# PE transposes in place of transposing transfers, refinement pieces between control rounds, and routing inside the iterations of the group in front

## The diff under test

The projection weight is loaded as bf16 and turned on TensorE at the end of attention; the head turns each normed block on TensorE, ScalarE empties it from PSUM, and it is stored turned, so that the loop loads its tokens by plain transfers. The head's projection uses three pairs of PSUM banks in place of four. In the loop, part F goes in steps of two pieces behind single control rounds: block 1 of group g - 2 within part B, block 0 of group g - 1 within part D of block 0. The routing of group g + 1 is done within group g: its tiles ahead of part C, its logits behind it, the turn of the choices between the two halves of part D, the masks in the second half. The halting logits are copied by VectorE, and their sigmoid runs among the sigmoids of the control rounds. `finish` moves between the two halves of `first` and of `second`.

```diff
@@ att_sync, att_gpsimd, att_tensor, att_scalar
-        e.dma_start_transpose(out=projwTv, in_=s_pw).then_inc(sem["d_pwT"], 16)
+        for k in range(8):
+            g.dma_start(out=pwst[:, k * 1024:(k + 1) * 1024], in_=proj_w[k * 128:(k + 1) * 128, :]) \
+                .then_inc(sem["d_pw"], 16)
+        for k in range(8):
...
+            for c in range(8):
+                mm = t.transpose(bank(k % 4).bitcast(BF16)[:, c * 128:(c + 1) * 128],
+                                 pwst[:, k * 1024 + c * 128:k * 1024 + (c + 1) * 128], identb)
+            mm.then_inc(sem["t_pt"], 1)
+        for k in range(8):
+            a.wait_ge(sem["t_pt"], k + 1)
+            a.activation(out=projwTv[:, :, k * 128:(k + 1) * 128],
+                         in_=bank(k % 4).bitcast(BF16).rearrange("p (c n) -> p c n", c=8), func=AF.Copy) \
+                .then_inc(sem["a_pt"], 1)
@@ head_tensor
-            if B >= 4:
-                t.wait_ge(sem["v_p2"], B - 3)
+            if B >= 3:
+                t.wait_ge(sem["v_p2"], B - 2)
...
+            if B >= 3:
+                turn(B - 3)
+        for b in range(13, 16):
+            turn(b)
@@ head_scalar
+    def copy_turned(a, b):
+        a.wait_ge(sem["t_xt"], b + 1)
+        if b >= 2:
+            a.wait_ge(sem["d_st%d" % (b % 2)], 16 * (b // 2))
+        a.activation(out=hxT[b % 2], in_=pt[b % 2], func=AF.Copy).then_inc(sem["a_xt"], 1)
@@ ffn_sync
-            e.dma_start_transpose(out=xfTv, in_=s_xf[g * 256:(g + 1) * 256, :]).then_inc(sem["d_xfT"], 16)
+            for b in range(2):
+                e.dma_start(out=xfTv[:, :, b * 128:(b + 1) * 128],
+                            in_=s_xfT[2 * g + b].rearrange("p (c n) -> p c n", c=8)).then_inc(sem["d_xfT"], 16)
@@ ffn_tensor
         def part_b(g, b):
...
             for k in range(6):
                 control(rnd(g, 0, b, k), k % 3, b, 1 + k // 3)
+
+                if g >= 2 and 6 * b + k < 9:
+                    pieces_f(g - 2, 1, 2 * (6 * b + k), 2)
...
@@ part_d
+                if g >= 1 and b == 0:
+                    pieces_f(g - 1, 0, 2 * k, 2)
+                if g + 1 < NG and b == 1 and 4 <= k < 8:
+                    route_mask(g + 1, k - 4)
...
+        route_tiles(0)
+        route_logits(0)
+        route_turn(0)
+        for i in range(4):
+            route_mask(0, i)
         for g in range(NG):
             part_a(g)
-            if g >= 2:
-                part_f(g - 2, 1)
             if g >= 1:
                 flip_last(g - 1)
             part_b(g, 0)
...
+            if g + 1 < NG:
+                route_tiles(g + 1)
             for name in ("i1", "v1"):
                 t.wait_ge(sem[left(g, name)[0]], left(g, name)[1])
-            first_layers(g, "C", [intTv[:, kc, :] for kc in range(8)] + [vTv[:, kc, :] for kc in range(8)], 0)
+            first_layers(g, "C", [intTv[:, kc, :] for kc in range(8)] + [vTv[:, kc, :] for kc in range(8)])
             halt(g, 1)
-            if g >= 1:
-                part_f(g - 1, 0)
+            if g + 1 < NG:
+                route_logits(g + 1)
             part_d(g, 0)
+            if g + 1 < NG:
+                route_turn(g + 1)
             part_d(g, 1)
-        part_f(NG - 2, 1)
+        pieces_f(NG - 2, 1, 0, 16)
@@ ffn_vector
+        route(0)
+        route_turn(0)
         for g in range(NG):
-            route(g)
+            route_set(g)
             masked(g, 0)
-            if g >= 2:
-                finish(2 * (g - 2) + 1)
+            halt(g, 0)
             if g >= 1:
                 empty(g - 1, "j0", intTv[:, :, 0:128])
             first(g, 0)
+            if g >= 2:
+                finish(2 * (g - 2) + 1)
             first(g, 1)
             for b in range(2):
                 empty(g, "i%d" % b, intTv[:, :, b * 128:(b + 1) * 128])
-            v.wait_ge(sem["a_x"], left(g, "h1")[1])
-            v.tensor_scalar(ph1, hl1, 0.1, None, ALU.mult)
             masked(g, 1)
+            halt(g, 1)
+            if g + 1 < NG:
+                route(g + 1)
+            second(g, 0)
             if g >= 1:
                 finish(2 * (g - 1))
-            second(g, 0)
+            if g + 1 < NG:
+                route_turn(g + 1)
             second(g, 1)
```

More of the change, by code:

```diff
@@ L53, in build_nc @@
     s_x2 = spill("s_x2", [TOK, D], F32)
-    s_xf = spill("s_xf", [TOK, D], BF16)
+    s_xfT = spill("s_xfT", [16, 128, D], BF16)
     s_rc = spill("s_rc", [2, QS], F32)
@@ L139, in build_nc @@
     projb_r = nxt("projb_r", 1024, BF16)
+    pwst = nxt("pwst", 8 * 1024, BF16)
     ATT = place[0]
@@ L159, in build_nc @@
     hxf = [nxt("hxf%d" % i, 1024, BF16) for i in range(3)]
+    hxT = [nxt("hxT%d" % i, 1024, BF16) for i in range(2)]
     hst = nxt("hst", 24, F32)
@@ L287, in pre_gpsimd @@
                 .then_inc(sem["d_w%d" % (k % 4)], 16)
-        for k in range(8):
-            g.dma_start(out=s_pw[k * 128:(k + 1) * 128, :], in_=proj_w[k * 128:(k + 1) * 128, :]) \
-                .then_inc(sem["d_spw"], 16)
         for k in range(16):
@@ L294, in pre_gpsimd @@
                 .then_inc(sem["d_spw"], 16)
-        g.wait_ge(sem["d_spw"], 16 * 24)
+        g.wait_ge(sem["d_spw"], 16 * 16)
     def pre_sync(e):
@@ L609, in att_sync @@
         e.wait_ge(sem["d_bc"], 16)
-        e.wait_ge(sem["d_pwT"], 16)
         e.wait_ge(sem["d_f2s"], 256)
@@ L689, in att_tensor @@
                 values(m - 1)
+        t.wait_ge(sem["a_exp"], 1024)
+        t.wait_ge(sem["d_pw"], 128)
+        for k in range(8):
+            if k >= 4:
+                t.wait_ge(sem["a_pt"], k - 3)
+            for c in range(8):
+                mm = t.transpose(bank(k % 4).bitcast(BF16)[:, c * 128:(c + 1) * 128],
+                                 pwst[:, k * 1024 + c * 128:k * 1024 + (c + 1) * 128], identb)
+            mm.then_inc(sem["t_pt"], 1)
     def att_scalar(a):
@@ L722, in build_nc @@
         block.vector(att_vector)
-    sems("t_p", "v_m1", "g_r1", "v_p2", "v_m2", "g_r2", "a_xf")
+    sems("t_p", "v_m1", "g_r1", "v_p2", "v_m2", "g_r2", "a_xf", "t_xt", "a_xt", "d_st0", "d_st1")
     for k in range(3):
-        sems("d_hx%d" % k, "d_s2_%d" % k, "d_sf%d" % k)
+        sems("d_hx%d" % k, "d_s2_%d" % k)
     def head_sync(e):
@@ L737, in head_sync, with store_turned, turn @@
                     .then_inc(sem["d_hx%d" % (B % 3)], 16)
-            e.wait_ge(sem["a_xf"], B + 1)
-            e.dma_start(out=s_xf[B * 128:(B + 1) * 128, :], in_=hxf[B % 3]).then_inc(sem["d_sf%d" % (B % 3)], 16)
+            if B >= 3:
+                store_turned(e, B - 3)
+        for b in range(13, 16):
+            store_turned(e, b)
         for k in range(3):
             e.wait_ge(sem["d_s2_%d" % k], 16 * ((18 - k) // 3))
-            e.wait_ge(sem["d_sf%d" % k], 16 * ((18 - k) // 3))
-    def head_tensor(t):
+        for k in range(2):
+            e.wait_ge(sem["d_st%d" % k], 128)
+    def store_turned(e, b):
+        e.wait_ge(sem["a_xt"], b + 1)
+        e.dma_start(out=s_xfT[b], in_=hxT[b % 2]).then_inc(sem["d_st%d" % (b % 2)], 16)
+    def head_tensor(t):
+        def turn(b):
+            t.wait_ge(sem["a_xf"], b + 1)
+            if b >= 2:
+                t.wait_ge(sem["a_xt"], b - 1)
+            for c in range(8):
+                mm = t.transpose(pt[b % 2][:, c * 128:(c + 1) * 128], hxf[b % 3][:, c * 128:(c + 1) * 128], identb)
+            mm.then_inc(sem["t_xt"], 1)
         for B in range(16):
-            if B >= 4:
-                t.wait_ge(sem["v_p2"], B - 3)
+            if B >= 3:
+                t.wait_ge(sem["v_p2"], B - 2)
             for hf in range(2):
-                ps = bank(2 * (B % 4) + hf)
+                ps = bank(2 * (B % 3) + hf)
                 t.matmul(ps, onesb[0:1, :], projb_r[0:1, hf * 512:(hf + 1) * 512], start=True, stop=False)
@@ L804, in head_scalar @@
             if B >= 3:
-                a.wait_ge(sem["d_sf%d" % (B % 3)], 16 * (B // 3))
+                a.wait_ge(sem["t_xt"], B - 2)
             a.activation(out=hxf[B % 3], in_=hx2[B % 3], func=AF.Identity, scale=rs2[:, B:B + 1],
                          bias=nb2[:, B:B + 1]).then_inc(sem["a_xf"], 1)
+            if B >= 2:
+                copy_turned(a, B - 2)
+        copy_turned(a, 14)
+        copy_turned(a, 15)
+    def copy_turned(a, b):
+        a.wait_ge(sem["t_xt"], b + 1)
+        if b >= 2:
+            a.wait_ge(sem["d_st%d" % (b % 2)], 16 * (b // 2))
+        a.activation(out=hxT[b % 2], in_=pt[b % 2], func=AF.Copy).then_inc(sem["a_xt"], 1)
     with nc.Block() as block:
@@ L821, in build_nc @@
          "t_c", "a_c", "v_k", "v_cb", "a_xi", "d_xb", "t_w", "v_f", "v_fs", "g_fs", "a_f",
-         "d_out0", "d_out1", "v_one")
+         "d_out0", "d_out1", "v_one", "v_hc", "a_h")
     for k in range(RING):
@@ L844, in count_pass, with count_route @@
         pass_left.append((engine, 1 + sum(1 for x in pass_left if x[0] == engine)))
-    for g in range(NG):
-        count_tiles(g, "A", 9)
-        if g >= 1:
-            count_tiles(g - 1, "E", 16)
-        count_tiles(g, "C", 7)
```

(118 more changed lines are left out.)

27 lines of the change are left out of this document (12 added, 15 removed).

## The computation

```python
x = x + _layernorm(attention(_layernorm(x)))       # 16 heads of 64, D = 1024, out @ proj_w.T + proj_b
x = x + _layernorm(_forward(_layernorm(x)))        # below, xf = _layernorm(x)
logits = _gelu(xf @ router_w1 + router_b1) @ router_w2 + router_b2      # top 2 of 8 experts
v, integrated = 0, xf
for _ in range(2):
    ctx = concat([integrated, v])
    shared_ctrl = _gelu(ctx @ shared_w1 + shared_b1) @ shared_w2 + shared_b2
    ctrl        = _experts(ctx, idx, w1, b1, w2, b2)                    # for each of the two experts
    # _inl: v' = sigmoid(a)*v - softplus(b)*(x - mu);  x' = x + 0.1*sigmoid(g)*v'
    x_next, v_next = mix of _inl(shared_ctrl), _inl(ctrl of expert 1), _inl(ctrl of expert 2)
    halt = sigmoid(_gelu(integrated @ halt_w1 + halt_b1) @ halt_w2 + halt_b2)
    integrated += halt * (x_next - integrated);  v += halt * (v_next - v)
refined = _gelu(integrated @ refine_w1 + refine_b1) @ refine_w2 + refine_b2     # hidden 2048
out = xf + integration_weight * refined
```

## The kernel as it stood

| | us |
|---|---|
| time, median of 3 runs | 2656.72 (2655.07 to 2658.24) |
| the profiled execution's own time | 2662.29 |
| its span, slowest core | 2660.7 |
| TensorE busy (matmul) | 2212.1 (83%) |
| ScalarE busy | 1646.7 (62%) |
| VectorE busy | 1049.2 (39%) |

### One profiled run, no edit

One profiled execution on the slowest core, in us unless ns is written; L12 is line 12 of the kernel. 1 busy time (PEld: TensorE's weight loads), 2 busy tenths in 40 slices (PEclk: granted clock), 3 DMA queues, 4 the chain that ended last, 5 costly groups with the idle time before them and its releaser, 6 DMA issues. The chain is left out here.

```text
span 2660.7 us, 35968 instructions; the slowest of 8 cores (2643.4 to 2660.7 us)
## 1 busy us (share of the span) xinstructions
PE 2212.1 (83%) x11152; PEld 1027.1 (39%) x11152; DVE 1049.2 (39%) x1411; ACT 1646.7 (62%) x1928; POOL 232.0 (9%) x316
## 2 busy tenths in 40 slices
PE   5999981999999999999998757778787878878785
PEld 3434430333333333333333224535353444444442
DVE  5434641000010000100002855675756666666661
ACT  1343331999999999999994245545455555554541
POOL 1200003101000000000000400001010101010102
PEclk9999995999999999999998878889989898889888
DMA  9983419932223221122102730334342424242436
GB/s 176 165 133 98 135 66 133 103 70 53 57 53 64 57 41 29 29 43 39 29 9 62 263 87 8 80 103 143 103 143 92 154 95 152 87 159 88 151 112 212
DMA packets 247221, 257.75 MB, mean 97 GB/s; under 512 B 153649, under 2 KB 167985, under 8 KB 244866
## 3 DMA queue, kind: packets, MB, share of 16 engines
q1 hardware_dynamic: 199746, 218.24, 30.6%
q0 software_dynamic: 47296, 37.21, 9.0%
HBM read 222.94 MB, written 52.69 MB: 104 GB/s over the span
## 5 line engine op out<-in xcount | busy, mean ns | idle before, releaser
L696 ACT ACTIVATE Ab<-pf 128x1024 bf16<-128x1024 f32 x1024 | 943.3, 1194 | 59.4 <-PE pf L679 58.4
L679 PE MATMUL pf<-Ab,Vb 128*65 128x512 bf16 x2048 | 611.2, 379 | 69.3 <-ACT Ab L696 36.7
L665 PE MATMUL pf<-QTa,KTa 65*128 65x512 bf16 x2048 | 609.9, 379 | 30.5 <-DMA QTa<-C 29.6
L679 PEld LDWEIGHTS pf<-Ab,Vb 128*65 128x65 bf16 x2048 | 223.2, 110 | 310.2 <-issue 87.7
L1090 ACT ACTIVATE T<-pf 128x1024 f32<-128x1024 f32 x240 | 240.0, 1023 | 148.8 <-PE pf L973 63.0
L708 DVE COPY Osb<-pf 65x1024 f32<-65x1024 f32 x32 | 39.1, 1221 | 683.8 <-PE pf L679 683.8
L665 PEld LDWEIGHTS pf<-QTa,KTa 65*128 65x128 bf16 x2048 | 146.8, 96 | 355.2 <-issue 316.3
L968 PE MATMUL pf<-CW,HL 128*128 128x512 bf16 x480 | 158.3, 446 | 52.0 <-ACT T L1090 52.0
L395 PE MATMUL pf<-XnT,wT 128*128 128x512 bf16 x768 | 181.8, 383 | 2.0 <-DVE wT L445 1.0
L527 ACT ACTIVATE sqt<-Kst 128x512 bf16<-128x512 bf16 x64 | 40.3, 630 | 171.5 <-DVE Kst L470 171.3
L1021 PE MATMUL pf<-ring,hrT 128*128 128x512 bf16 x512 | 132.1, 411 | 6.0 <-DMA ring<-s_fw 5.1
(11 more groups left out here) (216 smaller groups left out, 2515.5 us busy)
## 6 DMA issues: line engine op xcount, KB each, us to landing
ring<-s_fw SPq DMA_DIRECT2D x384, 256.0 KB, 5.1
xt<-xb SPq DMA_DIRECT2D x32, 512.0 KB, 10.1
s_v<-Vst SPq DMA_DIRECT2D x8, 1040.0 KB, 6.2
Vb<-s_v SPq DMA_DIRECT2D x16, 520.0 KB, 9.9
s_kt<-Kst SPq DMA_DIRECT2D x8, 1024.0 KB, 4.2
KTa<-s_kt SPq DMA_DIRECT2D x16, 512.0 KB, 6.3
rb<-s_rc SPq DMA_DIRECT2D x32, 256.0 KB, 3.8
f2f<-fw SPq DMA_DIRECT2D x16, 512.0 KB, 7.4
```

Of the source, the lines that this page charges most:

```text
L665: mm = t.matmul(bank(2 * (m % 3) + hf), KTa[bi][0:65, kt * 128:(kt + 1) * 128], QTa[bi][0:65, q0:q0 + 512], start=True, stop=True)
L679: mm = t.matmul(bank(6 + hf)[0:65, :], Vbv[:, kt, :], Abuf[m % 3][:, hf * 512:(hf + 1) * 512], start=kt == 0, stop=kt == 31)
L696: a.activation(out=Abuf[m % 3], in_=bank(2 * (m % 3), 2), func=AF.Exp, scale=0.125) \
```

## Timing with the edit

Run time went down by 1.6%.

The changed kernel takes 2616.45 us against 2658.24 us for the kernel before on the same chip: ratio 0.9842, 95% interval 0.9830 to 0.9854, that is 42 us or 1.6% faster. The forecast was 2562 us, with a range of 2520 to 2612. The kernel before, measured beside every experiment, took 2658 us (median) each time, so the kernels are compared directly.

The account below looks back on a forecast made before the run. The prediction took the loop to be bound by order, vector chain stretches alternating with TensorE alone, with no engine full. Terms: 87 + 20 - 8 = 99 us less, about 2560 us; forecast 2562 us, range 2520 to 2612.

Parts of the forecast that it names:

- 87 from the loop: In the loop: net 13 to 14 us saved a group, over about 6.5 groups' worth, 87 us.
- 12 from the seam: From head into loop: 20 us saved on the token wait, less about 8 us for the head's transposes.
- What was freed: In each group's vector chain: part F of both blocks and routing move under other work, about 26 us.
- part F of 7.0 and 9.4 us: In each group's chain: part F of block 0, 7.0 us, and of block 1, 9.4 us, move under other work.
- routing of 9.4: Between the end of `second` and the next part F: routing of 9.4 us a group moves under other work.
- What comes back: In each group: longer rounds 3 us, `finish` twice some 6 us, masking behind part A about 3 us.
- 6 us for `finish` in its two places: In the vector chain: `finish` twice, each one full pass (1.28 us) and about as much statistics, some 6 us.
- 13 to 14 forecast: In the loop: net saving expected per group, in us, after what comes back.
- The 25.3 us that TensorE waited for the turned tokens: At the seam: this wait shrinks to a plain load of some 5 us, 20 us saved.
- The head was called TensorE bound: In the head: TensorE busy 60 of 60 us, so added transposes lengthen it, by about 8 us.
- the 128 transposes, forecast at 8 us: In the head: 128 transposes added on TensorE, costing about 8 us.
- The way to the other side: In parts B and D: TensorE becomes the limit, rounds wait for pieces, part E slides behind `first`; 2675 us; slower 0.07.

Follow-up runs that it names:

- the seam alone: Loop of the kernel before, behind the changed attention end, head and plain token loads: 2663.20 and 2661.96 us, against 2656.61 to 2660.18 before.

## Afterwards

### Why the prediction had the direction right and the size wrong

The forecast was 99 us less in sum, 87 from the loop and 12 from the seam (the way from the head into the loop). Measured were 42. Added up from the kernels on chip, in the order seam, routing, pieces: the seam alone cost about 4 us (2662 to 2663 us), the routing inside the group in front, with the halting logits' new way, gave about 29 (2633 us with part F left in one piece), and the pieces between the rounds about 17 (2616 us). The last two are not cleanly parted: with part F in one piece TensorE also waited 25 to 32 us for its weights, against 3 to 7 us before. So the main cause of the measured gain is the routing off the path between two groups, where the stretch from the end of `second` to the first update of the next group fell from 40.8 to 33.6 us; the pieces took it on to 27.6.

*What was freed* was sized too high. The forecast had 26 us a group, from part F of 7.0 and 9.4 us and routing of 9.4, of which 3 come back as masking and 3 as longer rounds. Measured, the stretch between groups lost 13.2 us and the one with part C 4.6, 17.8 in all, and 4.2 of these are a term that the forecast did not have (the collisions below). The routing was right: the 9.4 us between the end of `second` and part F became 3.5 us from there to the next group's first transposes. The term that was mis-sized is part F: pieces of 7.9 us still stand in the chain of one group, behind the first rounds of parts B and D, before the vector chain takes over, against 3 us forecast. No run takes these away, so this rests on the chain of waits.

*What comes back* has the step that failed: the forecast counted the work that the change inserts and left out that the inserted steps wait. Forecast were 6 us for `finish` in its two places, about 3 of them in the second half of `second`; that half gave back 7.9 us. The main cause of the missing gain is a new wait: TensorE's program carries the masks of the next group's routing among the last control rounds, the masks need the turned choices (which experts each token goes to), and VectorE copies those only behind the first half of `second` and behind `finish`. TensorE stood 40.0 us in seven groups, up to 6.1 us at a time, and the first 4 us behind each wait ran at the lower clock (0.50, mean of all cores). With the masks moved behind the last round, and nothing else changed, the kernel took 2590 us, 26 less, and a group 121.7 us in place of 126.4. With the copy ahead of `finish` it took 2595.5 us, with 22.6 us of that wait left. `finish` is only part of the cause: without it in between, TensorE still waited 4.6 us in group 0, and 38.4 us in seven groups with part F in one piece. Of the 4.7 us a group that moving the masks gave, 2.7 came in the second half of `second`; 2.2 came in the stretch with part C, at a higher granted clock (0.96 against 0.92), and why is not shown.

With the masks moved, a group is 11.9 us shorter than before, against the 13 to 14 forecast. That this comes near is partly luck: part F freed about 5 us less than forecast, `finish` cost 2 more (8.0 in place of 6, 1.9 of it the collision that is left), and 4.2 us came from collisions that the forecast did not know of.

*`finish` in the vector chain.* Forecast were 6 us for the two. In `first` it cost 2.8 us, of which 1.2 went away when its statistics were left out. In the second half of `second` it costs about 4.8 even where no masks follow: in the last group that half takes 24.35 us against 19.5 before. There the addition that GpSimd makes behind `finish` falls on a two-input operation of VectorE. On the timeline of after, the same operation in the first half, and in the second half with GpSimd's addition beside it:

```profile
2140.29 1.23 DVE L1410 TENSOR_TENSOR T<-T,T 128x1024 f32<-128x1024 f32 x1
...
2163.95 3.39 POOL L1474 TENSOR_TENSOR FO<-FO,XB 128x1024 f32<-128x1024 f32 x1 [7.94 <-ACT FO L1218]
2165.23 3.20 DVE L1410 TENSOR_TENSOR T<-T,T 128x1024 f32<-128x1024 f32 x1
```

That is 2.0 us longer, and it ends 1.1 us behind the end of GpSimd's addition, about its own length. The Trainium skill, GPSIMD Engine Reference, section Specifications, states that GpSimd shares its SBUF interfaces with VectorE, with contention for VectorE instructions of two SBUF inputs; the trace agrees, 3.20 us against 1.23. The collision is not new. In the kernel before there were two in each group, in the first half of `first` and in the first half of `second`, each 2.1 us longer (mean of all cores and groups 2 to 6; line numbers of the kernel before):

```profile
2091.78 2.52 POOL L1353 TENSOR_TENSOR FO<-FO,XB 128x1024 f32<-128x1024 f32 x1 [6.99 <-ACT FO L1122]
2092.02 3.37 DVE L1261 SCALAR_TENSOR_TENSOR T<-T,cw,T 128x1024 f32<-128x1024 f32 x1
...
2161.28 2.70 POOL L1353 TENSOR_TENSOR FO<-FO,XB 128x1024 f32<-128x1024 f32 x1 [13.73 <-ACT FO L1122]
2161.69 3.37 DVE L1296 SCALAR_TENSOR_TENSOR T<-T,cw,T 128x1024 f32<-128x1024 f32 x1
```

In the kernel after, the first is gone, because that addition now falls behind the vector chain of `first`, and the second has moved to the second half of `second`. So 2.1 us of what the stretch between groups gained, and 2.1 of what the stretch with part C gained, are this term. It was not taken away by itself in any run.

*The seam* was forecast 12 us faster and came out 4 slower. Two readings failed. The 25.3 us that TensorE waited for the turned tokens were taken as the price of the transposing transfer, with some 5 us for the plain load, which no row showed. The timelines show 7.5 us from the transposing transfer's issue to the first matmul and 8.1 for the plain load; the rest was the end of the head. The Trainium skill, DMA: Bandwidth & Descriptors, section Latency and other measured facts, gives 261 GB/s for a transposing transfer with a non-contiguous middle dimension, by which the 512 KB of a group's tokens are an estimated 2 us; the 7.5 us here hold the issue and the landing too. The head was called TensorE bound because TensorE was busy in 60 of 60 us of a window. But it ended with TensorE idle for 25 us: TensorE was done with the last projection 13.8 us before the last normed block began (1510.2, 1523.96). So the 128 transposes, forecast at 8 us, made the way from the first projection to the last normed block only 1.5 us longer (85.2 to 86.7 us, mean of the cores). What the turns lengthened more is the tail from the last normed block to the token load, from 4.1 to 8.0 us on the slowest cores (1523.96 to 1528.06, 1524.29 to 1532.24).

*Also outside the sum*: group 0 now does its routing alone ahead of its first layers. The first update of XI came 2.8 us later than before with the seam alone, and 6.1 us later in the full change (mean of the cores).

*The way to the other side*, TensorE as the limit within parts B and D, half happened: not as a full engine, but as one that stood at a wait and ran at the lower clock for a round or more behind it.

### What to carry to other kernels

When work is threaded into the gaps of an engine's program, each inserted step brings its own wait, and everything behind it in that program waits as well: for every insertion, ask which engine produces its input and what that engine does first. A wait's length is counted from when the waiter went idle; what its releaser costs is read from the releaser's own issue. An engine at full busy share in a window may still be done long before its stage is, so look at which engine ends the stage. And a sum that comes out near the measured one is checked term by term: here a forecast that was too high for one term was covered by collisions that went away.

### What the runs showed of the hardware

A transposing transfer of 256x1024 bf16 from DRAM and a plain load of the same tokens, already turned, took nearly the same from issue to use, 7.5 and 8.1 us, and in the loop neither was seen: with the plain loads alone a group took 133.7 us against 133.6. While TensorE stood for 5.9 us its granted clock fell from 1.00 to 0.50, and it rose again a round or more behind the wait; at the lower level three matmuls of 512 columns took 1.46 us, at the higher 0.82. With `finish`'s statistics left out, three rounds behind such a wait of 4.6 us came 4.1 us apart, and the time saved on VectorE was lost. One addition on GpSimd over 128x1024 f32 lengthened a VectorE operation beside it from 1.23 to 3.20 us, and another from 1.28 to 3.37.
